# Fourth layer of a four-layer attention kernel: keys and values placed through DRAM into block diagonals, scores in products of 512 columns

**Profiler page.** One profiled execution on the slowest core, in us unless ns is written; L12 is line 12 of the kernel. 1 busy time (PEld: TensorE's weight loads), 2 busy tenths in 40 slices (PEclk: granted clock), 3 DMA queues, 4 the chain that ended last, 5 costly groups with the idle time before them and its releaser, 6 DMA issues.

```text
span 143.2 us, 4060 instructions
## 1 busy us (share of the span) xinstructions
PE 134.4 (94%) x1615; PEld 106.7 (74%) x1615; DVE 98.9 (69%) x225; ACT 96.8 (68%) x270; POOL 60.2 (42%) x91
## 2 busy tenths in 40 slices
PE   7796999999999999999898999999998999999991
PEld 5594998987766777765786996858665876999990
DVE  5667696998434465588787757799999997920072
ACT  0435346599953757576966699998999978676420
POOL 8922892000000223310088888005058875499000
PEclk9999999999999999999999999999999999999999
DMA  4970000000000000000000000000000000000036
GB/s 87 322 259 0 0 2 5 0 2 0 5 0 0 5 0 0 5 0 0 0 0 5 2 2 5 0 2 5 0 0 5 0 5 5 0 5 5 5 104 189
DMA packets 5026, 3.69 MB, mean 26 GB/s; under 512 B 400, under 2 KB 4880, under 8 KB 5008
## 3 DMA queue, kind: packets, MB, share of 16 engines
q1 hardware_dynamic: 3376, 1.78, 4.4%
q10 hardware_dynamic: 1632, 1.66, 4.0%
HBM read 2.39 MB, written 1.05 MB: 24 GB/s over the span
## 4 chain that ended last, share of the span: by engine, by line
PE 72%; DVE 19%; DMA 3%; issue 2%; POOL 1%; ACT 1%
PE bank L691 11%; PE bank L750 8%; PE bank L636 8%; PE bank L730 5%; PE bank L738 5%; PE bank L702 4%; DVE prob L496 3%; PE bank L675 3%; PE bank L688 3%; DVE prob L525 3%; DMA x_all<-in_x_dram 3%; PE bank L629 3%; PE bank L709 3%; PE bank L775 3%; PE bank L767 3%; DVE negmax L487 3%
## 5 line engine op out<-in xcount | busy, mean ns | idle before, releaser
L348 ACT ACTIVATE prob<-bank,negmax 128x256 f32<-128x256 f32 (+1 forms) x48 | 19.5, 415 | 16.8 <-DVE negmax L487 16.6
L288 POOL TENSOR_TENSOR prob<-prob,inv 128x512 f32<-128x512 f32 x16 | 16.4, 1043 | 19.2 <-DVE inv L535 19.2
L279 POOL TENSOR_TENSOR probT<-turned,packed 128x256 f32<-128x256 f32 x8 | 4.9, 612 | 35.4 <-DVE turned L507 35.4
L691 PE MATMUL bank<-probT,v 128*128 128x256 f32 x64 | 17.0, 388 | 1.1 <-issue 1.1
L513 DVE SCALAR_TENSOR_TENSOR xT<-bank,packed,xT 128x256 f32<-128x256 f32 x16 | 7.6, 482 | 13.0 <-PE bank L691 8.2
L356 ACT ACTIVATE kdiag<-prob 32x512 f32<-32x512 f32 x24 | 15.0, 627 | 1.5 <-DVE prob L574 1.2
L636 PE MATMUL bank<-packed,xT 128*128 128x128 f32 x96 | 15.6, 287 | 0.2 <-ACT prob L348 0.2
L730 PE MATMUL bank<-kdiag,qT 128*32 128x256 f32 x256 | 15.5, 382 | 0.0
L636 PEld LDWEIGHTS bank<-packed,xT 128*128 128x128 f32 x96 | 13.2, 190 | 2.1 <-issue 1.2
L691 PEld LDWEIGHTS bank<-probT,v 128*128 128x128 f32 x64 | 10.9, 190 | 3.9 <-issue 3.0
L487 DVE TENSOR_REDUCE negmax<-bank 128x2 f32<-128x512 f32 (+1 forms) x24 | 12.5, 523 | 0.3 <-PE bank L665 0.3
(11 more groups left out here) (92 smaller groups left out, 288.6 us busy)
## 6 DMA issues: line engine op xcount, KB each, us to landing
out_dram<-x_all SPq DMA_DIRECT2D x8, 128.0 KB, 2.0
packed<-in_pack_dram ACTq DMA_DIRECT2D x1, 708.5 KB, 7.1
x_all<-in_x_dram SPq DMA_DIRECT2D x2, 256.0 KB, 4.7
x_all<-in_x_dram ACTq DMA_DIRECT2D x2, 256.0 KB, 5.7
packed<-in_pack_dram SPq DMA_DIRECT2D x1, 198.0 KB, 6.1
packed<-in_pack_dram ACTq DMA_DIRECT2D x1, 192.0 KB, 6.4
packed<-in_pack_dram ACTq DMA_DIRECT2D x1, 162.0 KB, 3.3
packed<-in_pack_dram ACTq DMA_DIRECT2D x1, 48.0 KB, 6.0
```

The source lines that it names most:

```text
L288: nc.gpsimd.tensor_tensor(p, p, inv[g][:, t, :].unsqueeze(2).broadcast_to([128, HEADS, KEYS]), ALU.mult)\
L348: last = nc.scalar.activation(prob[g][:, t, 0:keys], psum("scores", layer, g)[:, keys * t:keys * t + keys], ACT.Exp, bias=negmax[g][:, t, ...
L691: last = mm(ps[:, 0:TOK], vals[:, k, :], probT[g][:, 0, TOK * k:TOK * k + TOK], start=k == 0, stop=k == TILES - 1)
```

**Starting point.**

| | before |
|---|---|
| median of 3 runs | 145.67 us (145.62 to 145.71) |
| the profiled execution's own time | 145.1 us |
| its span in the profile | 143.2 us |
| TensorE matmul (PE) busy | 134.4 us, 94%, 1615 instructions |
| TensorE weight load (PEld) busy | 106.7 us, 74% |
| VectorE (DVE) busy | 98.9 us, 69%, 225 instructions |
| ScalarE (ACT) busy | 96.8 us, 68%, 270 instructions |
| GpSimd (POOL) busy | 60.2 us, 42%, 91 instructions |
| granted TensorE clock | 1.00 of full speed in every slice |
| DMA | 5026 packets, 3.69 MB |

**Task.**

```python
qt = conv1x1(x, w_q, b_q).reshape(BS * N_HEADS, H * W, -1)          # 8 heads
xp = avg_pool_3x3_s2_same(x)                                        # 64 tokens
kt = conv1x1(xp, w_k, b_k).reshape(BS * N_HEADS, H * W // 4, -1)
vt = conv1x1(xp, w_v, b_v).reshape(BS * N_HEADS, H * W // 4, -1)
attn = softmax(einsum('bnd,bmd->bnm', qt, kt) / TEMP)
out = einsum('bnm,bmd->bnd', attn, vt).reshape(BS, H, W, -1)
return conv1x1(out, w_o, b_o) + x
```

**Patch.** The keys' and values' weights are no longer repeated: one product makes the keys with the channels on the partitions, one the values with the tokens on the partitions. Each gets its bias (ScalarE, VectorE), is stored to DRAM by the SyncE queue, and is loaded from there into place: eight loads for the keys, one for each chunk c, into a `kdiag` of eight blocks, and two for the values into `vdiag`. There are two buffers of `kdiag` for four pairs, so the loads of the third and fourth pairs wait for the scores of the first and second. The queries have one product instead of two. The scores have one product of 512 columns for each head, with all eight chunks. It reads `kdiag` in runs of eight columns and writes the bank with jumps of 32 B between neighbouring columns. The strip copies and the values' transposes are gone. In the list of steps the first projection moves to just behind the first queries.

```diff
-        kdiag = [sb(f"kdiag{i}", [128, STRIPS, 2 * HEADS * KEYS]) for i in range(IMAGES // 2)]
+        kdiag = [sb(f"kdiag{n}", [128, HEADS, HEADS, PAIR * PTOK]) for n in range(KEY_BUFFERS)]
...
-        steps += [("pool", 3, 1), ("kv", 3, 3), ("q", 3, 3), ("vd", 3, 1), ("scores3", 3, 1), ("share3", 3, 2), ("probT3", 3, 2),
+        steps += [("pool", 3, 1), ("q", 3, 3), ("kv", 3, 0), ("scores3", 3, 5), ("share3", 3, 2), ("probT3", 3, 2),
                   ("xb", 3, 1), ("pv", 3, 1), ("x", 3, 2), ("y", 3, 6)]
...
+        sequence.remove(("kv", 3, 0))
+        sequence.insert(sequence.index(("q", 3, 0)) + 1, ("kv", 3, 0))
...
+            for step, layer, g in sequence:
+                if step == "kv":
+                    i = g // PAIR
+
+                    sp.wait_ge(s_key_rows, i + 1)
+                    sp.dma_start(k_dram[i], kT[i][:, :]).then_inc(s_keys_out[i], 16)
+                    wait_drained(sp, "kv", 3, g)
+                    sp.dma_start(v_dram[i], vt[i][:, :]).then_inc(s_vals_out[i], 16)
+                    if i == 0:
+                        sp.wait_ge(s_zero, QUARTERS + IMAGES // PAIR)
+                    if i >= KEY_BUFFERS:
+                        for t in range(TILES):
+                            wait_filled(sp, f"scores{t}", 3, PAIR * (i - KEY_BUFFERS) + PAIR - 1)
+                    sp.wait_ge(s_keys_out[i], 16)
+                    rows = k_dram[i].rearrange("(c e) n -> e c n", e=DH)
+                    for c in range(HEADS):
+                        sp.dma_start(kdiag[i % KEY_BUFFERS][DH * c:DH * c + DH, c, :, :], rows).then_inc(s_keys[i], 16)
+                    sp.wait_ge(s_vals_out[i], 16)
+                    rows = v_dram[i].rearrange("(j m) (c e) -> (m c) j e", m=HEADS, e=DH)
+                    for c2 in range(2):
+                        sp.dma_start(vdiag[i][KEYS * c2:KEYS * c2 + KEYS, :, c2, :], rows).then_inc(s_vals[i], 16)
+                if step == "y":
...
             def keys_values3(g):
...
-                half = HEADS // 2
-                for k in range(2):
-                    ps = begin(f"kv{k}", 3, g)
-                    for c in range(half * k, half * k + half):
-                        at = 128 * (c % half)
-                        last = mm(ps[:, at:at + 2 * PTOK], part["w3kv"][:, 128 * c:128 * c + 128],
-                                  poolT[g // 2][:, :, :, :].rearrange("p i h w -> p (i h w)"), start=True, stop=True)
-                    last.then_inc(*filled_by(f"kv{k}", 3, g))
+                ps, pooled = begin("kv", 3, g), poolT[g // PAIR][:, :, :, :].rearrange("p i h w -> p (i h w)")
+                mm(ps[:, 0:PAIR * PTOK], part["w3k"], pooled, start=True, stop=True)
+                mm(ps[:, PAIR * PTOK:PAIR * PTOK + C], pooled, part["w3v"], start=True, stop=True).then_inc(*filled_by("kv", 3, g))
 
             def queries3(g):
-                ps = begin("q", 3, g)
-                for a in range(HALVES):
-                    last = mm(ps[:, TOK * a:TOK * a + TOK], part["w3q"][:, 128 * a:128 * a + 128], xT[g][:, :], start=True, stop=True)
-                last.then_inc(*filled_by("q", 3, g))
-
-            def turn_values3(g):
...
+                mm(begin("q", 3, g)[:, 0:TOK], part["w3q"], xT[g][:, :], start=True, stop=True).then_inc(*filled_by("q", 3, g))
 
             def score3(g, t):
+
                 wait_drained(pe, "q", 3, g)
-                pe.wait_ge(s_strips, g // 2 + 1)
-                pe.wait_ge(s_strips_act, g // 2 + 1)
+                i = g // PAIR
+                pe.wait_ge(s_keys[i], 16 * HEADS)
                 ps = begin(f"scores{t}", 3, g)
-                for a in range(HALVES):
-                    for s in range(STRIPS):
-                        j = STRIPS * t + s
-                        key = KEYS * (HEADS * (g % 2) + j)
-                        last = mm(view(ps[STRIP * s:STRIP * s + STRIP, TOK * a:TOK * a + TOK], STRIPS),
-                                  qT[g][:, a, HTOK * j:HTOK * j + HTOK], kdiag[g // 2][:, :, key:key + KEYS], start=True, stop=True)
+                for s in range(STRIPS):
+                    j = STRIPS * t + s
+                    key = PTOK * (g % PAIR) + HKEY * j
+                    last = mm(ps[STRIP * s:STRIP * s + STRIP, :].rearrange("p (c m k) -> p c k m", c=HEADS, m=HKEY),
+                              qT[g][:, 0, HTOK * j:HTOK * j + HTOK],
+                              kdiag[i % KEY_BUFFERS][:, :, :, key:key + HKEY], start=True, stop=True)
                 last.then_inc(*filled_by(f"scores{t}", 3, g))
...
             def apply3(g):
 
-                wait_drained(pe, "vd", 3, g - g % 2)
+                pe.wait_ge(s_vals[g // PAIR], 16 * 2)
```

More of the change, by code:

```diff
@@ L18 @@
 STRIPS, STRIP = 4, 32
-HALVES = HEADS // STRIPS
+PAIR = 2
 HTOK = TOK // HEADS
@@ L26 @@
 BIG = float(2 ** 100)
+KEY_BUFFERS = 2
 def constants():
@@ L55, in everywhere @@
         return np.broadcast_to(v.reshape(1, -1), (128, v.size))
[L57 to L66, removed]
     def beside(v):
@@ L72, in strip @@
         return np.concatenate([w, np.zeros((w.shape[0], STRIP - w.shape[1]), np.float32)], axis=1)
-    bq3 = strips(i["L3_conv_b_q"].reshape(1, C)).reshape(HALVES, 128)
-    bkv3 = pair(i["L3_conv_b_k"], i["L3_conv_b_v"]).reshape(HEADS, 128).T
     return [
@@ L80, in arrange @@
          "bq1": beside(i["L1_conv_bq"]), "bk1": beside(i["L1_conv_bk"]), "bv1": column(i["L1_conv_bv"]),
-         "gamma1": everywhere(i["L1_conv_gamma"]), "gamma2": everywhere(i["L2_conv_gamma"]), "bq3": bq3.T},
+         "gamma1": everywhere(i["L1_conv_gamma"]), "gamma2": everywhere(i["L2_conv_gamma"]),
+         "bq3": column(i["L3_conv_b_q"])},
         {"w1q": strip(i["L1_conv_Wq"]), "w1k": strip(i["L1_conv_Wk"]), "w1v": i["L1_conv_Wv"],
          "w2q": strip(i["L2_conv_Wb"]), "w2k": strip(i["L2_conv_Wc"]), "w2v": i["L2_conv_Wd"]},
-        {"w3q": strips(i["L3_conv_w_q"]), "w3o": i["L3_conv_w_o"], "bo3": column(i["L3_conv_b_o"]), "bkv3": bkv3,
-         "w3kv": pair(i["L3_conv_w_k"], i["L3_conv_w_v"]).reshape(128, HEADS * 128)},
+        {"w3q": i["L3_conv_w_q"], "w3k": i["L3_conv_w_k"], "w3v": i["L3_conv_w_v"], "w3o": i["L3_conv_w_o"],
+         "bk3": column(i["L3_conv_b_k"]), "bo3": column(i["L3_conv_b_o"]), "bv3": everywhere(i["L3_conv_b_v"])},
     ]
@@ L131, in build @@
         poolT = [sb(f"poolT{i}", [128, 2, PSIDE, PSIDE]) for i in range(IMAGES // 2)]
-        kdiag = [sb(f"kdiag{i}", [128, STRIPS, 2 * HEADS * KEYS]) for i in range(IMAGES // 2)]
-        vdiag = [sb(f"vdiag{i}", [128, 2 * HEADS, 2, DH]) for i in range(IMAGES // 2)]
+        kdiag = [sb(f"kdiag{n}", [128, HEADS, HEADS, PAIR * PTOK]) for n in range(KEY_BUFFERS)]
+        vdiag = [sb(f"vdiag{i}", [128, PAIR * HEADS, 2, DH]) for i in range(IMAGES // PAIR)]
+        kT = [sb(f"kT{i}", [128, PAIR * PTOK]) for i in range(IMAGES // PAIR)]
+        vt = [sb(f"vt{i}", [128, C]) for i in range(IMAGES // PAIR)]
+        k_dram = [nc.dram_tensor(f"k_rows{i}", (128, PAIR * PTOK), f32, kind="Internal").ap() for i in range(IMAGES // PAIR)]
+        v_dram = [nc.dram_tensor(f"v_rows{i}", (PAIR * PTOK, C), f32, kind="Internal").ap() for i in range(IMAGES // PAIR)]
         windows = [probT[g][:, 1, 0:TOK].rearrange("p (t q) -> p t q", t=TILES) for g in range(IMAGES)]
@@ L151, in build @@
             for g in range(IMAGES):
-                if kind not in ("kv", "vd") and (kind, layer) not in (("qk", 1), ("qk", 2)):
+                if kind != "kv" and (kind, layer) not in (("qk", 1), ("qk", 2)):
                     due.append((start + g, -n, kind, layer, g))
@@ L164, in build @@
         order += [("group mean", 0, HALF)]
-        parts_of = {"kv": ("kv0", "kv1"), "scores3": ("scores0", "scores1"), "probT3": ("probT0", "probT1"),
+        parts_of = {"scores3": ("scores0", "scores1"), "probT3": ("probT0", "probT1"),
                     "norm": (), "scale": (), "turn": (), "pool": (), "setup": (), "xb": (), "share3": ()}
@@ L209, in build @@
         s_max, s_inv, s_scaled = (sem(n) for n in ("max_ready", "inv_ready", "prob_scaled"))
-        s_strips_act = sem("kdiag_strips_by_scalar")
         s_pool, s_xb = sem("pool_step"), sem("output_bias_added")
-        s_strips, s_max3, s_exp3, s_inv3, s_share3 = (sem(n) for n in (
-            "kdiag_strips_by_vector", "max3_ready", "exp3_ready", "inv3_step", "prob3_scaled"))
+        s_key_rows = sem("key_channels_ready")
+        s_keys_out, s_vals_out = ([sem(f"{n}_in_dram{i}") for i in range(IMAGES // PAIR)] for n in ("keys", "values"))
+        s_keys, s_vals = ([sem(f"{n}_placed{i}") for i in range(IMAGES // PAIR)] for n in ("keys", "values"))
+        s_max3, s_exp3, s_inv3, s_share3 = (sem(n) for n in (
+            "max3_ready", "exp3_ready", "inv3_step", "prob3_scaled"))
         def nth(step, layer, g):
@@ L226, in keys_of, with clear_kdiag @@
             return STRIP if layer == 1 else TOK
[L228 to L232, removed]
         POOL_STEPS, TURN_STEPS = 5, 3
-        DVE_STRIPS = 1
-        EARLY, LATE = 2, 2
```

(61 more changed lines are left out.)

**Forecast.** The prediction took TensorE to bound the fourth layer, VectorE for a while. Chain savings on these two summed to 9.5 us, less 2 us given back for the first pair's DRAM trip: 138.0 us expected, between 133.5 and 145.5 us.

**Effect.** Change in run time: -5.1%.

The kernel after takes 139.16 us (median of 4, 138.04 to 140.39) against 145.64 us before in the same comparison. The ratio is 0.9492, with a 95% interval of 0.944 to 0.9544, so it is about 7.4 us faster. (The median counts two executions of 140.2 and 140.4 us with a mean granted clock of 0.975; the ratio leaves them out.)

What follows compares the result with a forecast made beforehand.

Steps and rivals of the forecast that it cites:

- TensorE's shorter projections and queries: Fourth layer: fewer key and value products save 4.3 us, one query product less 2.1, the values' transposes 0.6.
- VectorE's additions and copies: Fourth layer: wide bias additions and strip copies leave VectorE's part of the chain, saving 2.5 us.
- nothing for ScalarE: Fourth layer: ScalarE loses its strip copies too, but no saving is counted, as the chain shows next to nothing of it.
- TensorE the limit before: Fourth layer: TensorE bounds the kernel with 72% of the whole chain, VectorE taking over for a while.
- their 1.86 us an image would stay: Fourth layer's scores: eight products of 512 columns replace sixteen of 256, moving the same columns, so the time is unchanged.
- The way to a slower kernel: Scores' short runs and jumping writes double their time, adding 8 x 1.86 us, ending near 153 us; slower overall had chance 0.20.
- Giving back 2 us for the first pair: First pair's DRAM trip: hidden behind TensorE's shortened work for some 6.5 us, so 2 us of the saving is lost.
- the forecast 7 to 9: Trip through DRAM between a pair's projection and scores: eviction, store and load together take 7 to 9 us.
- 1.9 us of packets: Load of a pair's keys from DRAM: 1024 packets estimated at 1.9 us over 16 engines.
- later pairs would have the time for their trip: Pairs after the first: they have the 7 to 9 us that eviction, store and load take.

Runs made afterwards that it cites:

- the keys placed early: Kernel after, with both key buffers filled once beforehand from weights in DRAM and the third and fourth pairs' key loads left out: 135.97 us, ratio 0.9423 to the kernel before.

**Why the prediction was right in its time and wrong in its way.**

The prediction was 138.0 us, between 133.5 and 145.5 us, and faster; measured were 139.16 us and a gain of 7.4 us by the ratio. The time was right, in part by luck: two terms of the sum had the right size, but its main step was wrong.

**The main cause.** Before the change, TensorE, ScalarE and VectorE were each nearly full in the fourth layer's first part: 34.6, 33.2 and 30.9 of the 35 us from 80 to 115 us. The kernel got faster because the change took work off all three at once. Relieving TensorE alone in the kernel before gained 1.9 us, relieving ScalarE alone 0.8 us. Conversely each engine's old work, put back by itself into the kernel after, cost most of the gain or all of it: VectorE's 4.3 us, TensorE's 4.3 us, ScalarE's 6.3 us, out of 6.0 us that lie behind the third layer's last scores. These costs add up to far more than the gain, as they must where any one of three engines can hold the rest. Not tried were VectorE relieved alone, two engines relieved together, and by themselves the two other parts of the change: the first projection moved in the list of steps, and one bank for a pair's projections where there were three with the values' transposes. Those two alone are not enough for the gain, since they stayed in place while one engine's old work undid most of it.

**The wrong step: summing along the chain and leaving ScalarE out.** The prediction counted 7.0 us for TensorE's shorter projections and queries, 2.5 us for VectorE's additions and copies, and nothing for ScalarE, since "the chain shows next to nothing of it". ScalarE had 1% of the chain and yet was 95% busy in that stretch. With its copies put back the kernel took 145.46 us, where the kernel before took 144.17 us beside it, and the chain ran through ScalarE from 77.6 to 109 us without a pause. The chain names one path; it doesn't say how close the next one is. TensorE's 7.0 us were worth 1.9 us by themselves, and VectorE's 2.5 us cost 4.3 us when they were put back. The total came out well by luck: the change happened to relieve ScalarE too, which the sum left out.

**What the time ends on after the change.** VectorE's softmax: 32.1 us for eight images, 86.2 to 118.3 us, with almost no pause, and TensorE only behind it. The prediction called TensorE the limit before, with VectorE taking over for a while; it did not ask which engine would be the limit once the work was gone.

**The scores.** That their 1.86 us an image would stay was right. 32 instructions of 256 columns took 1.86 us on the chain before; with TensorE's old work put back into the kernel after, 16 instructions of 512 columns, reading runs of eight and writing with jumps of 32 B, took 1.85 us. In the timeline an image's scores take 1.93 us before and 1.92 us after. The way to a slower kernel (short runs and jumps double the scores' time, 153 us) did not come about.

**The trip through DRAM.** Giving back 2 us for the first pair was about right: the wait is 2.08 us, and with the keys placed early 2.1 us went from the third layer's last scores on, though only 1.0 us by the ratios of the whole times. Its parts were mis-sized. The SyncE queue in the kernel after (start, us, line, operation, tiles):

```profile
77.08 0.34 SPq L245 DMA_DIRECT2D k_rows<-kT  x1
77.51 0.69 SPq L247 DMA_DIRECT2D v_rows<-vt  x1
79.43 3.71 SPq L256 DMA_DIRECT2D kdiag<-k_rows  x8
83.18 1.35 SPq L260 DMA_DIRECT2D vdiag<-v_rows  x2
```

From the keys' eviction, which starts at 76.67 us, to the scores at 85.09 us it is 8.4 us, within the forecast 7 to 9. But the load of the keys is not 1.9 us of packets: the queue needed 3.71 us to issue its eight transfers one after another, 0.46 us each, and a transfer landed 2.4 us after its issue (the median). The Trainium skill, page "DMA: Bandwidth & Descriptors", section "Issuing engines are not separate DMA queues", calls the time to initiate a transfer usually small beside the transfer itself. For one transfer this trace agrees: 0.46 us beside a landing of 2.4 us. For eight on one queue the issues add up to 3.71 us, more than one landing.

That later pairs would have the time for their trip was wrong: TensorE waited again, 2.0 us for the second pair's keys and 1.8 us for the third's. These two cost nothing, because VectorE was still at the image before: without any of the three waits (5.9 us) the kernel gained no more than 2.1 us.

**What to carry to other kernels.**

The chain of waits shows what was last, not what was nearly last. Before work taken off it is summed up, look at the busy time of every engine in that stretch alone, not over the span: an engine at 95% there takes over at once, and the gain of relieving one engine ends where the next stands. A change that relieves several nearly full engines together can bring far more than its parts: here 7.4 us (6.0 us in the part of the kernel that it touches), where relieving ScalarE alone brought 0.8 us and TensorE alone 1.9 us.

A trip through DRAM made of many transfers should be counted by its issues on the one queue too, and not by bytes and packets alone. Here each of the keys' loads took about 0.46 us to issue, each of the values' about 0.65 us.

**What the runs showed of the hardware that was not expected.**

The transposes of the images at the start took different times in different executions, with the same instructions on TensorE. From 4.5 to 10 us (sixteen instructions; busy us, mean ns; the wait before them) in the kernel after, and in the one with the keys placed early, whose instructions up to there are the same on TensorE:

```profile
L745 PE MATMUL bank<-packed,x_all 128*128 128x128 f32 x16 | 2.8, 317 | 0.9 <-DMA x_all<-in_x_dram 0.9
```

```profile
L743 PE MATMUL bank<-packed,x_all 128*128 128x128 f32 x16 | 4.2, 428 | 0.9 <-DMA x_all<-in_x_dram 0.9
```

The granted clock is 1.00 in both stretches. Without the change it is the same: 428 ns in the profile of the kernel before, 280 ns with its ScalarE relieved, which changes nothing in this stretch. It moves the whole kernel by about 1 us: the third layer's last scores start at 70.19 us in one and at 71.16 us in the other. Why was not tried.

TensorE's granted clock fell in some executions in which TensorE waited in the fourth layer. With VectorE's work put back TensorE waited three times for keys, up to 2.0 us each; from 100 to 105 us the granted clock was 0.67, so it was at the lower of its two levels, 1.2 GHz, for a part of it, and the scores of one image took 3.56 us instead of 1.92. VectorE's chain hid it there. In the profile of the kernel after, TensorE had three waits of 1.8 to 2.1 us and the granted clock stayed at 1.00 through all of them, so such waits alone do not settle it.
